# Eight-layer attention and feed-forward network: stages joined into three blocks, paired folds and 128-row products for maxima, filling products, four h buffers

## The diff under test

- Stages 0 to 2, 3 to 6, and 7 share a block each. Within a block, a stage's end is one semaphore: VectorE waits for its last result and adds one, and every engine of the next stage waits for that count. Semaphores are cleared once per block.
- wide_attention's products for the maxima contract over 128 rows (k_a, high and low parts of the context) in place of 64 (g.ctx_hi, which is no longer made in folded_attention).
- Filling products (128 x 128 of ones, f32, that nobody reads) are put before and behind the wait for the stage before, and between small steps of head_mix_ffn and expert_ffn.
- head_mix_ffn folds pairs of heads: 8 + 8 products over 128 rows in place of 16 + 16 over 64. The host lays the weights out for it (Wk with zeros between, twice the bytes). The folds of Wq and Wk wait for those two alone. Two copies move from VectorE to ScalarE and GpSimd.
- expert_ffn has four h buffers in place of two.

```diff
+def after_stage(engine, g, stages_done):
+    if stages_done:
+        engine.wait_ge(g.stage_done, stages_done)
...
 # each stage
-        block = c.enter_context(nc.Block())
+        sem, block, stages_done = (lambda n: g.sem(f"{name}_{n}")), g.block, g.stages
...
         def _(sp):
+            after_stage(sp, g, stages_done)
...
+            dve.wait_ge(mf, at(plan.steps[-1], "mf"))
+            dve.sem_inc(g.stage_done, 1)
...
 # wide_attention
-        PAUSE = {"F": 3, "Q1": 1, "Q2": 2}
+        PAUSE = {"F": 2, "Q1": 1, "Q2": 2}
...
+            fill_pause(nc, g, ps_s[SB - 1], 3)
+            after_stage(pe, g, stages_done)
...
-                    r0 = DC * (op["q"] % 2)
-                    nc.tensor.matmul(ps_m[(op["count"]["mm"] - 1) % MB][:, 0:n], q_a[r0:r0 + DC, op["par4"], q0:q0 + P],
-                                     g.ctx_hi[r0:r0 + DC, k0:k0 + n], start=True, stop=True).then_inc(mm, 1)
+                    nc.tensor.matmul(ps_m[(op["count"]["mm"] - 1) % MB][:, 0:n], q_a[:, op["par4"], q0:q0 + P],
+                                     k_a[:, k0:k0 + n], start=True, stop=True).then_inc(mm, 1)
...
 # folded_attention
-        timed += [(KT * (1 + s) + 1, dict(kind="H", part=s)) for s in range(4)]
...
+            fill_pause(nc, g, ps_m[0], 8)
+            after_stage(pe, g, stages_done)
...
 # head_mix_ffn
-            pe.wait_ge(ahead.arrived, ahead.all)
-            for h in range(H):
-                r = nc.tensor.matmul(ps_t[h // 8][:, h % 8 * DC:(h % 8 + 1) * DC], wq[:, h, :], wk[:, h, :], start=True, stop=True)
+            for n in ("wq", "wk"):
+                pe.wait_ge(ahead.each[n], 16)
+            for k in range(H // 2):
+                r = nc.tensor.matmul(ps_t[k // 4][:, k % 4 * P:(k % 4 + 1) * P], wq[:, k, :], wk[:, k, :], start=True, stop=True)
             r.then_inc(next_fold, 1)
...
-            for h in range(H):
-                r0, c0 = DC * (h % 2), h // 2 % 4 * D
-                r = nc.tensor.matmul(ps_q[h // 8][r0:r0 + DC, c0:c0 + D], wv[:, h, :], wo_n[:, h, :], start=True, stop=True)
+            pe.wait_ge(ahead.arrived, ahead.all)
+            for k in range(H // 2):
+                r = nc.tensor.matmul(ps_q[k // 4][:, k % 4 * D:(k % 4 + 1) * D], wv[:, k, :], wo_n[:, k, :], start=True, stop=True)
             r.then_inc(next_fold, 1)
+            pe.wait_ge(next_folded, 1)
+            fill_pause(nc, g, ps_t[1], 20)
...
                 nc.tensor.matmul(ps_y[t][:, 0:D], g.ones[0:1, :], bo[:, :], start=True, stop=False)
+                fill_pause(nc, g, ps_t[1], 1)
...
                 nc.tensor.matmul(ps_y[t][:, 0:D], oT[:, t, :], wo[:, :], start=False, stop=True).then_inc(o_mm, 1)
+                fill_pause(nc, g, ps_t[1], 1)
...
             half(0, 0)
+            fill_pause(nc, g, ps_t[1], 5)
             outputs(1)
...
 # expert_ffn
-    EARLY, LAG, HB = len(beside), 4, 6
+    EARLY, LAG, HB, AHEAD = len(beside), 4, 6, 4
...
+            if stages_done:
+                fill_pause(nc, g, ps_c[0], 4)
+            after_stage(pe, g, stages_done)
...
-            norm.turn(pe, ps_o)
+            norm.turn(pe, ps_o, ps_c[0], 5 if stages_done else 6)
+            fill_pause(nc, g, ps_c[0], 1)
...
-                    pe.wait_ge(split, m + 3)
+                    pe.wait_ge(split, m + 1 + AHEAD)
...
-                nc.vector.scalar_tensor_tensor(h[:, slot % 2, :], su[:, slot, :], g.cols[:, 8:9], ps_c[slot // REP % 2][:, 0:S],
+                nc.vector.scalar_tensor_tensor(h[:, slot % AHEAD, :], su[:, slot, :], g.cols[:, 8:9], ps_c[slot // REP % 2][:, 0:S],
...
 # network
-        for k, (_, run, _, _) in enumerate(phases):
-            ahead = weights(k + 1) if k + 1 < len(phases) else None
-            run(w, ahead)
-            w = ahead
+        for group in (range(0, 3), range(3, 7), range(7, 8)):
+            with ExitStack() as stages:
+                g.sem, g.stages = semaphores(nc, stages), 0
+                g.stage_done = g.sem(f"stage_done{group[0]}")
+                g.block = stages.enter_context(nc.Block())
+                for k in group:
+                    ahead = weights(k + 1) if k + 1 < len(phases) else None
+                    phases[k][1](w, ahead)
+                    w, g.stages = ahead, g.stages + 1
```

More of the change, by code:

```diff
@@ L59, in at, with semaphores @@
     return op["count"][name] - less
-def semaphores(nc, stack, name):
+def semaphores(nc, stack):
     taken = []
     def clear():
-        first = last = None
+        runs, first, last = {}, None, None
         for k, handle in enumerate(sorted(taken, key=lambda h: h.num)):
@@ L76, in sem @@
     def sem(n):
-        handle = stack.enter_context(nc.semaphore(f"{name}_{n}"))
+        handle = stack.enter_context(nc.semaphore(n))
         taken.append(handle)
         return handle
-    runs = {}
     stack.callback(clear)
     return sem
+def after_stage(engine, g, stages_done):
+    if stages_done:
+        engine.wait_ge(g.stage_done, stages_done)
 class Weights:
@@ L118, in load_part, with load @@
         sp.dma_start(self.tile[n][:, part, :], self.sources[n][:, part, :]).then_inc(self.each[key], 16)
-    def load(self, sp):
-        for dst, src in self.loads:
+    def load(self, sp, but=0):
+        self.all = 16 * (len(self.loads) - but)
+        for dst, src in self.loads[but:]:
             sp.dma_start(dst, src).then_inc(self.arrived, 16)
@@ L167, in root, with turn @@
         nc.scalar.activation(g.std[:, :], g.mv[:, :, 1], ACT.Sqrt, bias=g.cols[:, 0:1]).then_inc(self.std_done, 1)
-    def turn(self, pe, bank):
+    def turn(self, pe, bank, spare=None, fills=0):
+        if fills:
+            fill_pause(self.nc, self.g, spare, fills)
         for t in range(NT):
@@ L405, in _, with keep_busy @@
         def _(pe):
+            def keep_busy(times, bank=ps_m[1]):
+                for k in range(times):
+                    nc.tensor.matmul(bank[:, 0:P], g.ones[:, :], g.ones[:, :], start=True, stop=True)
+            if not first:
+                keep_busy(4, ps_s[0])
+            after_stage(pe, g, stages_done)
             pe.sem_inc(pv, PB)
@@ L431, in turn @@
                     nc.tensor.transpose(turn_bank[:, t * P:(t + 1) * P], xn[:, t, :], g.ident[:, :]).then_inc(turned, 1)
-            def keep_busy(times, bank=ps_m[1]):
-                for k in range(times):
-                    nc.tensor.matmul(bank[:, 0:P], g.ones[:, :], g.ones[:, :], start=True, stop=True)
             if first:
                 pe.wait_ge(ones_made, 1)
-            keep_busy(8 if first else 4)
+            keep_busy(8 if first else 5)
             turn()
@@ L571, in _ @@
         def _(act):
+            after_stage(act, g, stages_done)
             if first:
@@ L687, in _ @@
         def _(dve):
+            after_stage(dve, g, stages_done)
             dve.sem_inc(mf, 1)
@@ L864, in wide_attention @@
     with ExitStack() as c:
-        sem = semaphores(nc, c, name)
+        sem, block, stages_done = (lambda n: g.sem(f"{name}_{n}")), g.block, g.stages
         sb = lambda n, s, d=F32: c.enter_context(nc.sbuf_tensor(f"{name}_{n}", s, d))
@@ L1147, in _ @@
             plan.run(emit)
+            dve.wait_ge(mf, at(plan.steps[-1], "mf"))
+            dve.sem_inc(g.stage_done, 1)
         @block.gpsimd
         def _(pool):
+            after_stage(pool, g, stages_done)
             pool.sem_inc(sp_, POOLED)
@@ L1572, in _ @@
             plan.run(emit)
+            dve.wait_ge(tail_added, HG * QT)
+            dve.sem_inc(g.stage_done, 1)
         @block.gpsimd
         def _(pool):
+            after_stage(pool, g, stages_done)
             def emit(op):
@@ L1660, in weighted @@
             return prod2[:, t, :].rearrange("p (h d k) -> p h d k", h=H, d=DH)[:, h0:h1, :, :], v
-        block = c.enter_context(nc.Block())
         @block.sync
         def _(sp):
-            ahead.load(sp)
+            after_stage(sp, g, stages_done)
+            ahead.load_each(sp, "wq", "wk")
+            ahead.load(sp, but=2)
         @block.tensor
@@ L1733, in _ @@
         def _(act):
+            after_stage(act, g, stages_done)
             act.wait_ge(moments_done, NT)
             nc.scalar.activation(g.std[:, :], g.mv[:, :, 1], ACT.Sqrt, bias=g.cols[:, 0:1]).then_inc(std_done, 1)
+            act.wait_ge(folded, 1)
+            nc.scalar.activation(wqkv[:, D:C3], ps_q[0][:, 0:2 * D], ACT.Copy).then_inc(keys_copied, 1)
             act.wait_ge(squares, 2)
@@ L1783, in _ @@
             exponents(0)
+            queries_out()
             exponents(1)
-            queries_out()
+            values_out()
             turned_out(0)
@@ L1802, in _ @@
         def _(pool):
+            pool.wait_ge(w.arrived, w.all)
+            nc.gpsimd.tensor_copy(bdb[:, :], bdown[:, 0:1].broadcast_to([DC, P])).then_inc(ready, 1)
+            after_stage(pool, g, stages_done)
             for t in range(NT):
@@ L1839, in _ @@
             nc.vector.tensor_tensor(sq[:, :, 1], sq[:, :, 0], g.mv[:, :, 1], ALU.mult).then_inc(squares, 1)
```

(29 more changed lines are left out.)

20 lines of the change are left out of this document (6 added, 14 removed).

## The computation

```python
x = x + _L0_xattn_ref(_layernorm(x), ctx_512, ctx_512, ...)   # x: 256 x 128 per core, ctx: 1601 x 64, 16 heads of 8
x = x + _L0_ffn_ref(_layernorm(x), ...)                       # attention among 16 heads of a token, then 8 experts with soft gates
x = x + _L1_xattn_ref(_layernorm(x), ctx_512, ...)            # 16 heads of 64
x = x + _L1_ffn_ref(_layernorm(x), ...)                       # quantised linear, depthwise conv, silu, quantised linear
x = x + _L2_xattn_ref(_layernorm(x), ctx_512, ctx_512, ...)   # one head of 128
x = x + _L2_ffn_ref(_layernorm(x), ...)                       # 8 experts of 256, routed
x = x + _L3_xattn_ref(_layernorm(x), ctx_512, ...)            # 16 heads of 8
x = x + _L3_ffn_ref(_layernorm(x), ...)                       # 32 experts of 64 and a shared one, routed

def _L2_xattn_ref(query, key, value, Wq, bq, Wk, bk, Wv, bv):
    q = jnp.einsum('bld,de->ble', query, Wq) + bq
    k = jnp.einsum('bld,de->ble', key, Wk) + bk
    v = jnp.einsum('bld,de->ble', value, Wv) + bv
    scores = jnp.einsum('bqe,bke->bqk', q, k)
    attn = jax.nn.softmax(scores, axis=-1)
    return jnp.einsum('bqk,bke->bqe', attn, v)
```

## Baseline

| what | value |
|---|---|
| median of 3 runs | 537.63 us (535.68 to 565.95) |
| the profiled execution | 536.0 us, its slowest core's span 534.1 us |
| cores' spans | 527.2 to 534.1 us |
| granted TensorE clock, mean of a core | 0.894 to 0.906 |
| busy: TensorE / VectorE / ScalarE / GpSimd | 468.9 / 336.4 / 315.6 / 301.5 us |

### Profiler output for the unedited kernel

How to read it: one execution, slowest core, us unless ns; L and a number is a source line. 1 busy time by engine, 2 the same in 40 slices (tenths; PEclk the granted TensorE clock), 3 DMA queues, 4 the chain that set the end, 5 groups by cost and what they waited for, 6 DMA issues and landing times. The chain is left out here.

```text
span 534.1 us, 10461 instructions; the slowest of 8 cores (527.2 to 534.1 us)
## 1 busy us (share of the span) xinstructions
PE 468.9 (88%) x4000; PEld 267.3 (50%) x4000; DVE 336.4 (63%) x747; ACT 315.6 (59%) x521; POOL 301.5 (56%) x234
## 2 busy tenths in 40 slices
PE   6799999877868999999998976996978999998585
PEld 4455555536423455555554565543645555555363
DVE  5588888239558656566654676424746988880473
ACT  5677898731622656455544454044657778997453
POOL 3899688408100987797779300030539997993044
PEclk7899999966569999999999988566979999999699
DMA  7200022041010000000000000001020001321000
GB/s 164 73 1 4 17 85 82 10 95 30 0 41 0 2 0 1 0 2 1 1 1 2 1 12 3 0 1 44 1 64 1 2 1 46 86 81 31 2 0 11
DMA packets 10108, 13.34 MB, mean 25 GB/s; under 512 B 3382, under 2 KB 5569, under 8 KB 9931
## 3 DMA queue, kind: packets, MB, share of 16 engines
q1 hardware_dynamic: 9899, 12.27, 8.6%
q10 hardware_dynamic: 160, 0.41, 0.4%
HBM read 12.54 MB, written 0.13 MB: 24 GB/s over the span
## 5 line engine op out<-in xcount | busy, mean ns | idle before, releaser
L750 DVE TENSOR_REDUCE a_mx<-a_ps_m 128x1 f32<-128x512 f32 x192 | 122.5, 685 | 29.1 <-PE a_ps_m L509 28.2
L637 ACT ACTIVATE a_prob<-a_ps_s 128x1024 f32<-128x1024 f32 (+1 forms) x112 | 105.1, 959 | 23.4 <-PE a_ps_s L466 19.4
L1465 DVE TENSOR_REDUCE a_mx<-a_ps_m 128x1 f32<-128x400 f32 (+1 forms) x128 | 69.0, 571 | 42.3 <-PE a_ps_m L1306 41.1
L1393 ACT ACTIVATE a_prob<-a_ps_s 128x1024 f32<-128x1024 f32 (+1 forms) x56 | 53.5, 960 | 44.8 <-PE a_ps_s L1283 44.5
L1587 POOL TENSOR_TENSOR a_sum_w<-a_sum_w,a_prob 128x1024 f32<-128x1024 f32 x29 | 68.2, 2352 | 5.7 <-ACT a_prob L1393 2.4
L509 PE MATMUL a_ps_m<-a_k,a_q 128*128 128x512 f16 (+1 forms) x256 | 70.5, 339 | 0.5 <-DVE a_mx L750 0.5
L466 PE MATMUL a_ps_s<-a_q,a_k 128*128 128x512 f16 (+1 forms) x208 | 63.2, 381 | 1.2 <-ACT a_q L669 0.7
L486 PE MATMUL a_ps_o<-a_prob,a_v 128*9 128x128 f32 (+1 forms) x1664 | 54.5, 273 | 0.0
L486 PEld LDWEIGHTS a_ps_o<-a_prob,a_v 128*9 128x9 f32 (+1 forms) x1664 | 40.7, 90 | 16.6 <-issue 16.2
L1295 PE MATMUL a_ps_o<-a_prob,ctx_v 128*64 128x256 f32 (+1 forms) x416 | 48.7, 383 | 0.0
L1583 POOL TENSOR_TENSOR a_sum_w<-a_prob 128x1024 f32<-128x1024 f32 x8 | 18.8, 2346 | 47.3 <-ACT a_prob L1393 47.3
(11 more groups left out here) (401 smaller groups left out, 848.5 us busy)
## 6 DMA issues: line engine op xcount, KB each, us to landing
a_raw_w<-in_f_wg SPq DMA_DIRECT2D x7, 256.0 KB, 5.1
a_raw_w<-in_f_wu SPq DMA_DIRECT2D x7, 256.0 KB, 3.2
a_raw_w<-in_f_wd SPq DMA_DIRECT2D x7, 256.0 KB, 3.3
weights<-in_f_we SPq DMA_DIRECT2D x1, 512.0 KB
weights<-in_a_wq SPq DMA_DIRECT2D x1, 512.0 KB, 5.4
weights<-in_a_wo SPq DMA_DIRECT2D x1, 512.0 KB, 8.9
weights<-in_f_w SPq DMA_DIRECT2D x2, 256.0 KB, 2.7
ctx_v<-in_ctxV SPq DMA_DIRECT2D x1, 416.0 KB, 5.0
```

The lines of the kernel that those rows point to most:

```text
L637: nc.scalar.activation(prob[0:n, m % PB, 0:width], op["slot"][0:n, 0:width], ACT.Exp).then_inc(ex, 1)
L750: nc.vector.reduce_max(mx[:, op["par"], op["j"], op["piece"]:op["piece"] + 1], bank[:, 0:n], AX.X).then_inc(mr, 1)
L1393: nc.scalar.activation(prob[0:n, m % PB, 0:width], ps_s[m % SB][0:n, 0:width], ACT.Exp).then_inc(ex, 1)
L1465: nc.vector.reduce_max(mx[:, op["q"], op["j"], op["piece"]:op["piece"] + 1], ps_m[(op["count"]["mm"] - 1) % MB][:, 0:n], AX.X).then_inc(mr, 1)
```

## On the chip

Faster: a run takes 2.2% less time than it did.

The changed kernel takes 524.98 us (median of 4 runs, 524.85 to 525.95) against 537.12 us. One of the four runs behind the 537.12 us was in the chip's slower state (565.95 us); the median of the other three is 536.6 us, and the ratio goes by these. It is 0.978, 95% interval 0.977 to 0.980: 2.2% faster. The prediction said 516 us with a range of 508 to 526. The gain is 11.6 us where 22.5 us were summed.

A forecast was written before the change was run, and what follows sets the result against it. Short stages and seams, paced by latencies and a slow TensorE, were to gain 4 + 9 + 3.5 + 4 + 2 = 22.5 us: 537.6 - 22.5 = 515 us, taken as 516 for filling delaying real products; range 508 to 526.

The forecast's parts named there:

- The reading of the clock: Wide attention: granted clock 0.50 although TensorE is fully busy; with 128 rows and filling, 1.00 by the first maxima.
- 64-row products hold the clock down: Wide attention: the 64-row products for the maxima were read as what keeps the granted clock at 0.50.
- the reading of the wide attention: Wide attention: 4 us from eight maxima, 3.6 us from four pairs of exponentials, 1.5 us other steps, 9 us together.
- The seams: Five of seven barriers between stages become one semaphore, some 0.1 us left of each: 5 x 0.8 = 4 us.
- The warm starts: Starts of the folded attention and both expert stages begin on a warm TensorE: 4 us together, an estimate.
- its rival: Clock stays at 0.50, 8 us of filling eats the seams' gain, about 534 us; within 2% was given 0.10.
- The head mix: Second half of the head mix, held by the low clock: paired folds and filling should raise it, 3.5 us.
- The h buffers: Both expert stages: with four buffers the chain h, cast, remainder no longer closes on itself; about 1 us each, 2 us.

## Looking back

### Why the direction was right and the gain half the size

**The main cause.** The kernel went from 536.6 to 525.0 us, and most of these 11.6 us come from one line: the maxima of the wide attention contract over 128 rows in place of 64. With nothing else changed the kernel took 529.1 us against 536.7, 7.6 us less, and that stage 23.4 us in place of 31.7. Taken back out of the changed kernel, the same line cost 4.6 us (529.6 against 525.0), as the filling then carried a part of the clock. The prediction read this from the clock, 0.50 in stretches in which TensorE was busy without a gap, and named 64 rows as the cause; it forecast 9 us for the stage and the whole change gave 10.0.

**The reading of the clock led to the right line, and was not complete.** Two things happen when 128 rows take the place of 64. The clock: after 9.30 us of unbroken work on 64-row and filling products it was still at 0.50, and with 128-row products it rose within 2.6 us of the first. The overlap: the weight load that follows a 64-row product starts after 0.34 us of idleness at the low clock and 0.18 us at the high one, and the 64-row load behind a filling product waits too; between 128-row products there is no such wait. A maximum costs 1.16 us with 64 rows and 0.76 us with 128 at a clock of 0.50, and 0.69 and 0.49 us at 1.00, the last being VectorE's own pace. So of the eight maxima's gain, 8 x 0.40 = 3.2 us would have come without any change of clock, by an estimate from these rows. The Trainium skill (TensorE: Matmul & The Clock Gate, "What's actually happening") puts the clock down to how busy TensorE has recently been. By that rule the wide attention of before should have been at full speed; the trace has 9.30 of 9.30 us busy at 0.50, so busy time as the profile counts it, with waits for weight loads in it, does not decide alone.

**"64-row products hold the clock down" is too strong.** This is the step in the reading of the wide attention that failed in part. With 64 rows put back into the changed kernel, filling across the seam brought the stage in at 1.00 on five cores, and within 2.8 us on the other three. On five it stayed there through all maxima; on three it fell in their middle, and 8 to 13 us into the stage it had fallen on all eight. The kernel took 529.6 us. In the kernel before, one core of eight was at 1.00 through all maxima. So in these runs 64-row products did not pull a high clock down at once, and on seven of eight cores they did not raise a low one. Nor did 128 rows always raise it: with 128-row maxima and scores, one core of the changed kernel was busy 10.10 of 10.10 us at 0.50. The 128-row products also follow each other more closely (0.76 us in place of 1.16 at the same clock), and no run separates the one from the other. What decides the rise, and the fall (all eight cores with 64 rows, two of eight with 128), is open.

**The seams: 4 us forecast, 1.8 measured.** This step failed. The prediction took 0.8 us for each of five joined seams, with 0.1 us left of each, which no row had shown (0.15 to 0.70 us are left), and took the other two as they were. The five do give 3.7 us together (0.95, 1.09, 1.73, 0.93, 1.06 became 0.15, 0.35, 0.44, 0.70, 0.40). But the two seams that are left, ends of blocks of three and four stages, went from 0.77 to 1.65 and from 1.12 to 2.21 us, 2.0 us in all. With every stage in its own block again, they were 0.96 and 1.36 us. What grew is the clearing of semaphores: in the longer one, seven clears over 1.3 us where the kernel before has two over 0.3.

**The warm starts: 4 us forecast, nothing measured.** This is the larger failure. Without any of the new filling the kernel took 525.3 us, with it 525.0. The filling does raise the clock: the mean of a core was 0.936 to 0.960 with it, 0.915 to 0.934 without. It gives 1.65 us in the wide attention, 0.9 us in the first expert stage and nothing in the folded attention (161.3 us with and without it). But it takes 1.0 us in the last stage, where six products start at the low clock behind a barrier, last 2.90 us and stand in front of the transposes (with these six alone left out that stage took 33.15 us in place of 33.95), and 1.2 us in the second small attention, where on six cores the clock now starts high and is at 0.50 from 8 to 12 us into the stage, in the middle of the key projections; before, it was low for the first 6 us, in which little hung on it. The prediction allowed 1 us for filling that delays real products; its rival, that filling would cost 8 us and leave the time at 534 us, did not come either.

**The head mix: 3.5 us forecast from filling and paired folds, 2.75 measured, for other reasons.** 0.74 of it is the seam behind it. VectorE's wait for the second output product is 1.98 us where it was 2.22, although the clock doubled: five filling products stand in front of the transpose it needs. On core 2:

```profile
136.53 0.29 DVE L1955 TENSOR_TENSOR f_o<-f_ps_u,f_einv 128x128 f32<-128x128 f32 x1
...
136.86 1.27 PE L144 MATMUL f_ps_t<-ones 128*128 128x128 f32 x10
...
137.97 0.27 PE L1741 MATMUL f_ps_u<-ident,f_o 128*128 128x128 f32 x1
```

The input is there at 136.82 and the transpose starts at 137.97. On three other cores the clock was at 0.50 here, the transpose started 2.8 to 3.3 us behind its input, and VectorE's wait was 3.65 to 5.08 us; on two of them the stage took 39.7 us, more than before. Without the filling the stage took 36.0 us, with it 35.95 (medians of the cores). In blocks of their own and without the filling it took 38.7 us, as before the change, although the folds were paired there; so what the stage gained hangs on the joining. A part of it shows in the traces without the filling. Joined, TensorE does the stage's first products, which need nothing of x, from 0.54 us ahead of the first statistics; behind a barrier it starts them together with the statistics. VectorE's first step on their result then starts 4.5 to 6.0 us into the stage in place of 6.5. The rest of the 1.8 us beyond the seams is not explained.

**The h buffers: 2 us forecast, 2.5 measured.** With two buffers again the kernel took 527.5 us. The prediction was right in the chain that closes on itself, but not in where it costs: it read it in the loop, and the loop takes the same time with two. The gain is in the last chunks: with two, a pair takes 1.80 us around the chain VectorE, ScalarE, GpSimd; with four, GpSimd works back to back at 0.65 us.

The sum as it came out: 7.6 us for the rows (4.6 when they are taken out of the changed kernel), 2.5 for the buffers, 1.8 net for the joining by the seams in the traces, 0.3 for the filling. That is 9.2 to 12.2 us, where 11.6 were measured. The parts were not all taken from the same kernel, and what the head mix gained beyond its seam and what the second small attention lost are not in it, so that it comes near is partly luck. It is luck too that the time fell inside the range: 524.98 us is at its upper end of 526, and half of the forecast gain did not come.

### What to carry to other kernels

When TensorE is busy without a gap and its granted clock is still 0.50, look at how many rows its products contract over and at idle gaps in front of its weight loads, before adding work to keep it warm: 128 rows in place of 64 cost nothing here and gave 7.6 us, while some 65 unread products gave 0.3. Put unread products only where TensorE surely waits longer than they last at the low clock; ahead of an operand that comes 1.7 us after a barrier, six at 0.48 us each are in the way. When stages are joined to save barriers, count what the remaining barriers take over: here they gave back 2.0 of 3.7 us.

### What the runs showed of the hardware that was not expected

- The 128-row weight load behind a 64-row product waits (idle 0.34 us at a clock of 0.50, 0.18 us at 1.00), and a 64-row load behind a 128-row product starts 0.42 us after that product in place of 0.11; a 128-row load behind a 128-row f16 product of 400 columns starts with it.
- TensorE can be busy without a gap over 128 rows and stay at 0.50: 10.10 of 10.10 us in the scores of the wide attention on one core of the changed kernel.
- Semaphore clears are done one behind the other at a block's end: seven over 1.3 us, two over 0.3 us.
- The same code's stage changes with where the clock falls: the wide attention of the changed kernel takes 21.5 us on a core where the clock stays at 1.00 and 25.3 us where it falls 11.5 us in; cores of one run differ in this.
- A change in one stage moves the clock in later, untouched ones: with only the wide attention's products changed, the last expert stage took 35.3 us on all cores in place of 34.1, with 0.50 from 0 to 7.6 us and again from 14.4 to 17.8 us into it. Part of a gain can be given back that way.
